# Graph attention on one core: selectors and the edge network's first layer on two halves of TensorE's rows, loop orders rewritten

**Profiler page.** One profiled execution on the slowest core, in us unless ns is written; L12 is line 12 of the kernel. 1 busy time (PEld: TensorE's weight loads), 2 busy tenths in 40 slices (PEclk: granted clock), 3 DMA queues, 4 the chain that ended last, 5 costly groups with the idle time before them and its releaser, 6 DMA issues.

```text
span 2783.1 us, 46389 instructions
## 1 busy us (share of the span) xinstructions
PE 2375.9 (85%) x12225; PEld 1637.2 (59%) x12225; DVE 2362.2 (85%) x3147; ACT 1354.1 (49%) x2644; POOL 1839.4 (66%) x1744
## 2 busy tenths in 40 slices
PE   2111589999999999999999999999999999999832
PEld 2000256666666666666666766666666666667521
DVE  7676467899999989999899989999899999999835
ACT  2100345555555555555555555555555555555411
POOL 2553277777777777777777777777777777776021
PEclk8555689999999999999999999999999999999956
DMA  8985222445454445555444544545455455455341
GB/s 246 257 203 143 69 75 78 134 150 149 149 149 147 149 141 149 147 148 147 140 149 144 149 143 146 147 146 148 141 148 147 147 147 148 147 146 148 100 130 49
DMA packets 228746, 399.33 MB, mean 143 GB/s; under 512 B 62545, under 2 KB 93061, under 8 KB 227944
## 3 DMA queue, kind: packets, MB, share of 16 engines
q1 hardware_dynamic: 165910, 277.42, 31.8%
q0 software_dynamic: 53904, 110.47, 16.5%
q10 hardware_dynamic: 8634, 8.07, 0.9%
HBM read 312.84 MB, written 82.94 MB: 142 GB/s over the span
## 4 chain that ended last, share of the span: by engine, by line
PE 74%; DVE 9%; DMA 5%; issue 5%; SPq 2%; POOL 2%; ACT 0%; DVEq 0%; POOLq 0%; ACTq 0%
PE bank L1179 15%; PE bank L1181 12%; PE bank L1180 12%; PE bank L1202 7%; PE bank L1191 7%; PE bank L1207 6%; DMA keep_c<-keep_d 3%; PE bank L1227 3%; PE bank L1259 3%; PE bank L1174 2%; PE bank L1156 2%; DVE run_c L1438 2%; DVE z_l L1684 2%; PE bank L1163 1%; PE bank L1162 1%
## 5 line engine op out<-in xcount | busy, mean ns | idle before, releaser
L791 POOL DMA_INDIRECT gathered<-xtab_d,src_g x784 | 833.6, 1063 | 346.6 <-issue 203.7
L791 POOL DMA_INDIRECT gathered<-qtab_d,dst_g x784 | 823.3, 1050 | 256.4 <-issue 234.8
L1677 DVE TENSOR_TENSOR xa_t<-bank,r_r 128x512 f32<-128x512 f32 x980 | 652.7, 683 | 149.2 <-PE bank L1202 143.1
L1179 PE MATMUL bank<-z_h,wt_h 128*128 128x512 f32 x1568 | 709.8, 453 | 12.4 <-DVE val L1706 11.4
L1181 PE MATMUL bank<-z_h,wt_l 128*128 128x512 f32 x1568 | 619.6, 395 | 0.7 <-issue 0.6
L1180 PE MATMUL bank<-z_l,wt_h 128*128 128x512 f32 x1568 | 617.4, 394 | 0.0
L1684 DVE TENSOR_TENSOR z_l<-xa_t,z_h 128x1024 fp32r<-128x1024 f32 x392 | 477.2, 1217 | 42.9 <-ACT z_h L933 41.8
L933 ACT ACTIVATE z_h<-xa_t 128x512 fp32r<-128x512 f32 x784 | 476.7, 630 | 9.4 <-DVE xa_t L1677 7.6
L1179 PEld LDWEIGHTS bank<-z_h,wt_h 128*128 128x128 f32 x1568 | 300.0, 191 | 208.4 <-issue 153.6
L1202 PE MATMUL bank<-s,sel 128*128 128x512 bf16 x980 | 349.4, 389 | 7.7 <-issue 5.7
L943 ACT ACTIVATE kq_h<-h_all 128x512 fp32r<-128x512 f32 x196 | 124.1, 633 | 458.2 <-DVE h_all L1703 458.2
(11 more groups left out here) (248 smaller groups left out, 3896.7 us busy)
## 6 DMA issues: line engine op xcount, KB each, us to landing
nrow_d<-x_r SPq DMA_DIRECT2D x196, 288.0 KB
ea<-in_ea_t SPq DMA_DIRECT2D x392, 128.0 KB
exb<-exd_d SPq DMA_DIRECT2D x196, 256.0 KB
dmb<-exd_d SPq DMA_DIRECT2D x196, 256.0 KB
ea_c<-in_ea_t SPq DMA_DIRECT2D x56, 448.0 KB
gathered<-xtab_d,src_g POOLq DMA_INDIRECT x784
gathered<-qtab_d,dst_g POOLq DMA_INDIRECT x784
keep_c<-keep_d SPq DMA_DIRECT2D x56, 112.0 KB
```

Of the source, the lines that this page charges most:

```text
L791: rows_in = pool.indirect_dma_start(rows[:, c % 4, k, :], None, table, bass.IndirectOffsetOnAxis(ap=picked[:, s, at:at + 1], axis=0))
L1179: pe.matmul(ps[:, :], wt_h[rows, w, :], high, start=start, stop=False)
L1677: dve.tensor_tensor(z[:, i, :], bank[2 + (NJ * c + i) % 2][:, :], xt[:, c % 2, :], ALU.mult).then_inc(z_ok, 1)
```

**Old kernel.**

| | before |
|---|---|
| median of 3 runs | 2789.62 us (2781.43 to 2792.14) |
| the profiled execution's own time | 2784.98 us |
| span of the profile | 2783.1 us |
| mean granted clock of TensorE | 0.921 |
| TensorE busy (matmul) | 2375.9 us, 85% |
| VectorE busy | 2362.2 us, 85% |
| ScalarE busy | 1354.1 us, 49% |
| GpSimd busy | 1839.4 us, 66% |
| share of TensorE in the chain that ended last | 74% |

**Task.**

```python
def tensor_product(x_e, sh, w, C):
    acc = sh[:, 0:1] * (x_e @ C[:, 0, :])
    for s in range(1, 9):
        acc = acc + sh[:, s:s + 1] * (x_e @ C[:, s, :])
    return acc * w

def mlp2(x, w1, b1, w2, b2):
    return jax.nn.relu(x @ w1 + b1) @ w2 + b2

wk = mlp2(edge_features, k_w1, k_b1, k_w2, k_b2)      # 64 -> 64 -> 128
wv = mlp2(edge_features, v_w1, v_b1, v_w2, v_b2)
k = tensor_product(x_dst, edge_sh, wk, Cqk).reshape(-1, H, DQK)
v = tensor_product(x_dst, edge_sh, wv, Cv).reshape(-1, H, DV)
attn = jnp.einsum('ehd,ehd->eh', q[edge_src], k)
# softmax of attn over the edges of a node, weighted sum of v, output projection
```

**Change tried.** The selectors of harmonics 1 to 8 use only rows 0 to 63 of the array, and the first layer of the edge network becomes a plain float32 matmul on rows 64 to 127, with weights and edges there alone (one copy of the edges is loaded instead of two; `edge_high` and `edge_low` are gone). A new step `halves` issues one 256-column part of `hidden` for chunk c + 2 and then two selectors for chunk c + 1. Two selectors fill one two-bank tile `ps_s`, which one VectorE product reads; there is one such tile, and `z` has a wait on the subtraction of the chunk before. `hidden` now writes the bank of the row and query transposes. The orders of the steps on TensorE, VectorE and ScalarE are new; `products` is cut into `keys` and `values`, and the keys of the last two weight chunks come before their values and have a signal of their own (`acck_ps`), which the key product waits for instead of the end of all.

```diff
-            def hidden(j, c):
-                done(pe, eal_ok, j, c)
-                past(pe, wv_ok, j, c, 1)
-                pe.matmul(ps_hw[:, :], wt_h[:, W1KV, :], ea_hl[:, c % 2, :], start=True, stop=False)
-                pe.matmul(ps_hw[:, :], wt_l[:, W1KV, :], ea_hl[:, c % 2, :], start=False, stop=True
-                          ).then_inc(hid_ps, 1)
+            def hidden(j, c, f):
+                if f == 0:
+                    landed(pe, ea_in, j, c)
+                    past(pe, qt_ok, j, c, 1)
...
+                edges = slice(f * HG, (f + 1) * HG)
+                return pe.matmul(ps_qr[:, edges], w1kv[D:P, :], ea[D:P, c % 2, edges], start=True, stop=True)
...
             def spread(j, c, i):
                 if i == 0:
                     landed(pe, s3_in, j, c)
-                if not isinstance(j, int) or c * NJ + i >= 2:
-                    done(pe, z_ok, j, c, NJ, i - 1 - NJ)
-                pe.matmul(bank[2 + (NJ * c + i) % 2][:, :], sel[:, i, :], s3[:, c % 4, :], start=True, stop=True
-                          ).then_inc(shb_ps, 1)
+                if not isinstance(j, int) or c * NS + i >= 1:
+                    done(pe, z_ok, j, c, NS, i - NS)
+                if i < 2:
+                    for k in range(2):
+                        mm = pe.matmul(ps_s[:, k, :], sel[0:D, 2 * i + k, :], s3[0:D, c % 4, :], start=True, stop=True)
+                else:
+                    mm = pe.matmul(ps_s[:, 0, :], sel[:, NINTH, :], s3[:, c % 4, :], start=True, stop=True)
+                mm.then_inc(shb_ps, 1)
...
+            def halves(j, c, f):
+                if live(j, c + 2):
+                    mm = hidden(j, c + 2, f)
+                    if f == 1:
+                        mm.then_inc(hid_ps, 1)
+                if live(j, c + 1):
+                    spread(j, c + 1, f)
+
             def body(j, c):            # TensorE
+                batch_turn(j, s, c)        # every seventh chunk
+                keys(j, c, 0)
+                values(j, c, 0)
+                halves(j, c, 0)
+                weights(j, c + 1)
+                ninth(j, c)
+                halves(j, c, 1)
+                keys(j, c, 1)
+                values(j, c, 1)
+                keys(j, c, 2)
+                keys(j, c, 3)
+                row_turn(j, c - LAG)
+                values(j, c, 2)
+                values(j, c, 3)
+                q_turn(j, c + 2)
+                spread(j, c + 1, 2)
+                scores(j, c - 1)
+                x_turn(j, c + 3)
...
             def outer(j, c, i):        # VectorE
-                dve.tensor_tensor(z[:, i, :], bank[2 + (NJ * c + i) % 2][:, :], xt[:, c % 2, :], ALU.mult
-                                  ).then_inc(z_ok, 1)
+                if i < 2:
...
+                    if not isinstance(j, int) or c >= 1:
+                        done(dve, zl_ok, j, c, NLOW, i + 1 - 2 * NLOW)
+                    both = xt[:, c % 2, :].rearrange("p (o g) -> p o g", o=1).to_broadcast([P, 2, G])
+                    dve.tensor_tensor(z[:, 2 * i:2 * i + 2, :], ps_s[:, :, :], both, ALU.mult).then_inc(z_ok, 1)
...
             def body(j, c):            # VectorE
+                sum_values(j, c - LAG)
+                outer(j, c + 1, 0)
+                key_query(j, c + 1)
+                outer_low(j, c, 1)
+                scores_low(j, c - 1)
+                outer_low(j, c + 1, 0)
+                outer(j, c + 1, 1)
+                weigh_keys(j, c)
+                weigh_values(j, c + 1 - LAG)
+                take_values(j, c)
+                outer(j, c + 1, 2)
```

More of the change, by code:

```diff
@@ L28 @@
 NF = NJ - 1
-CK, CV, W1KV = 0, NF, 2 * NF
-NW = 2 * NF + 1
+NINTH = NF
+NS = 3
+CK, CV = 0, NF
+NW = 2 * NF
+QR = 4
 H = 8
@@ L111, in gnn_two_layers @@
         w9kv = sb("w9kv", [P, O])
+        w1kv = sb("w1kv", [P, O])
         head_sel = sb("head_sel", [P, 2 * BP - H], F32R)
@@ L194, in gnn_two_layers @@
         end_b = early("end_b", [P, 4, NT], I32)
-        sel_f = early("sel_f", [SP3, NJ * P])
+        sel_f = early("sel_f", [SP3, NJ, P])
         past_end = early("past_end", [P, 2 * HG // P], I32)
@@ L239, in gnn_two_layers @@
         line_b = xa_t[:, 2 * WJ * P + PIECES:2 * WJ * P + 2 * PIECES]
-        ea2 = sb("ea2", [P, 2, G])
-        ea_hl = sb("ea_hl", [P, 2, G], F32R)
+        ea = sb("ea", [P, 2, G])
         exb = sb("exb", [P, 2, G])
@@ L256, in gnn_two_layers @@
         kq_l = sb("kq_l", [P, G], F32R)
-        qt = sb("qt", [P, 2, G])
+        qt = sb("qt", [P, QR, G])
         wv = sb("wv", [P, 2, G])
         x_flat = x_r[:, :, :].rearrange("p t d -> p (t d)")
-        z = xa_t[:, 0:NJ * G].rearrange("p (j g) -> p j g", j=NJ)
+        z = xa_t[:, 0:(NF + 1) * G].rearrange("p (j g) -> p j g", j=NF + 1)
         num = x_flat[:, 0:2 * G].rearrange("p (b g) -> p b g", b=2)
@@ L296, in gnn_two_layers, with bank_of @@
         w_two = hid[:, 0:2 * NT * H].rearrange("p (i t h) -> p i t h", i=2, t=NT)
-        bank = [ctx.enter_context(nc.psum_tensor(f"bank{i}", [P, G], F32)) for i in range(8)]
-        ps_xw, ps_hw, ps_s0, ps_s1, ps_k, ps_v, ps_qr, ps_att = bank
+        def bank_of(name):
+            return ctx.enter_context(nc.psum_tensor(name, [P, G], F32))
+        ps_xw, ps_hw = bank_of("ps_xw"), bank_of("ps_hw")
+        ps_s = ctx.enter_context(nc.psum_tensor("ps_s", [P, 2, G], F32))
+        ps_k, ps_v, ps_qr, ps_att = bank_of("ps_k"), bank_of("ps_v"), bank_of("ps_qr"), bank_of("ps_att")
+        bank = [ps_xw, ps_hw, ps_s[:, 0, :], ps_s[:, 1, :], ps_k, ps_v, ps_qr, ps_att]
         bad_step = sem("bad_step")
@@ L375, in gnn_two_layers @@
         qg_in = [sem(f"qg_in{i}") for i in range(2)]
-        eah_ok = sem("eah_ok")
-        eal_ok = sem("eal_ok")
         batch_in = sem("batch_in")
@@ L426, in gnn_two_layers @@
         acc_ps = sem("acc_ps")
+        acck_ps = sem("acck_ps")
         ninth_ps = sem("ninth_ps")
@@ L448, in gnn_two_layers @@
         ALL_CONSTS = 16 * len(CONSTS)
-        WEIGHTS = [(sel_f, a["sel"]), (headones, a["headones"]),
+        sel_by_chunk = a["sel"].rearrange("k (j m) -> k j m", m=P)
+        WEIGHTS = [(sel_f[0:SP3, :, :], sel_by_chunk), (headones, a["headones"]),
                    (wt[:, CK:CK + 4, :], a["c_k"][0:8 * D, :].rearrange("(j p) o -> p j o", p=P)),
@@ L452, in gnn_two_layers @@
                    (w9kv[0:D, :], a["c_k"][8 * D:9 * D, :]), (w9kv[D:P, :], a["c_v"][8 * D:9 * D, :]),
-                   (wt[0:D, W1KV, 0:D], a["k_w1"]), (wt[0:D, W1KV, D:P], a["v_w1"]),
-                   (wt[D:P, W1KV, 0:D], a["k_w1"]), (wt[D:P, W1KV, D:P], a["v_w1"]),
+                   (w1kv[D:P, 0:D], a["k_w1"]), (w1kv[D:P, D:P], a["v_w1"]),
                    (w2kv[0:D, :], a["k_w2"]), (w2kv[D:P, :], a["v_w2"]),
@@ L617, in load_edge @@
             def load_edge(j, c):
-                past(sp, eal_ok, j, c, 2)
+                past(sp, hid_ps, j, c, 2)
                 hold()
[L620 to L623, removed]
+                sp.dma_start(ea[D:P, c % 2, :], edges_t[:, bass.ds(group(j, c) * G, G)]).then_inc(ea_in[c % 2], 16)
+                past(sp, shb_ps, j, c, 4, NS)
                 hold()
@@ L838, in _ @@
             act.wait_ge(padded, 1)
-            act.activation(sel[0:SP3, :, :].rearrange("k j m -> k (j m)"), sel_f[:, :], ACT.Copy).then_inc(sel_done, 1)
+            act.activation(sel[0:SP3, :, :], sel_f[0:SP3, :, :], ACT.Copy).then_inc(sel_done, 1)
             act.activation(wt_h[:, :, :], wt[:, :, :], ACT.Copy).then_inc(wth_ok, 1)
@@ L912, in _ @@
             act.wait_ge(qtab_out, 16)
[L914 to L917, removed]
             def front_x(j, c):
                 done(act, xt_ps, j, c)
-                past(act, z_ok, j, c, 2, NJ)
+                past(act, z_ok, j, c, 2, NS)
                 act.activation(xt[:, c % 2, :], ps_xw[:, :], ACT.Copy).then_inc(xt_ok, 1)
@@ L926, in front_h @@
                 past(act, wv_ps, j, c, 1)
-                act.activation(hid[:, :], ps_hw[:, :], ACT.Relu, bias=b1kv[:, :]).then_inc(hid_ok, 1)
+                act.activation(hid[:, :], ps_qr[:, :], ACT.Relu, bias=b1kv[:, :]).then_inc(hid_ok, 1)
             def outer_high(j, c, i):
@@ L931, in outer_high @@
                     past(act, acc_ps, j, c, 2)
-                done(act, z_ok, j, c, NJ, i + 1 - NJ)
+                done(act, z_ok, j, c, NS, i // 2 + 1 - NS)
                 act.activation(z_h[:, c % 2, i, :], z[:, i, :], ACT.Copy).then_inc(zh_ok, 1)
@@ L936, in front_q @@
                 done(act, qt_ps, j, c)
-                past(act, kq_ok, j, c, 2)
-                act.activation(qt[:, c % 2, :], ps_qr[:, :], ACT.Copy).then_inc(qt_ok, 1)
+                past(act, kq_ok, j, c, QR)
+                act.activation(qt[:, c % QR, :], ps_qr[:, :], ACT.Copy).then_inc(qt_ok, 1)
             def scores_high(j, c):
@@ L981, in body @@
             def body(j, c):
+                s = batch_at(c, 10)
+                if live_batch(j, s):
+                    batch_turned(j, s)
+                if live(j, c + 2):
```

(172 more changed lines are left out.)

**Effect.** Run time went up by 2.0%.

The changed kernel is slower: a median of 2841.68 us (2838.87 to 2844.63, 4 runs) beside 2785.52 us for the kernel before in the same session, a ratio of 1.0201 with a 95% interval of 1.0171 to 1.023. The profiled execution's span is 2837.1 us beside 2783.1 us. In the loop, one chunk (the mean spacing of VectorE's scan `sum_values`, which runs once a chunk, over 440 to 2560 us) went from 11.56 to 11.96 us. Chunk times of the runs further down are taken in the same way over 440 to 2400 us, since the faster ones leave the loop before 2560 us.

What follows compares the result with a forecast made beforehand. The prediction took TensorE to bound the loop: about 105 us saved, 20 to 30 us of it taken back, so 2790 less about 80. It gave 2712 us, range 2668 to 2790, with a 0.76 chance of faster.

Steps and rivals of the forecast that it cites:

- TensorE is the limit: Attention loop before the change: TensorE bounds it, busy 2129 of 2160 us between 420 and 2580 us.
- The chunk of 11.5 us that was forecast from: Attention loop before the change: 196 chunks, one taking about 11.5 us, read from the 420 to 2580 us window.
- 0.5 us a chunk is removed from TensorE: Selectors and hidden layer on TensorE: overlapping row halves cut about 1.6 us a chunk to about 1.1, about 105 us in all.
- GpSimd's gathers make about 11 us a chunk, so GpSimd comes close to being the next limit: GpSimd in the loop: eight gathers of 1.07 us, about 0.39 us idle before each, without the part waiting for TensorE.
- The single-buffered selector tile costs 0.1 us a chunk: Two-bank selector tile: selector pairs wait for a 1.2 us product; 0.1 us a chunk, 20 to 30 us, estimated given back.
- The way named for a slower end: TensorE's two halves: without bfloat16/float32 overlap, 2.0 us a chunk against 1.6, about 2865 us; chance of slower 0.13.

**Why the prediction was wrong.**

**The main cause.** The change moved the limit of the loop from TensorE to GpSimd, and in the same stroke made GpSimd's gathers longer, because more of them now run into `z_l`, VectorE's 1.22 us subtraction for the low part of `z` (1.82 a chunk instead of 1.46), and earlier in it (0.43 us after its start instead of 0.65), and stand until it has ended. Gathers went from 1.06 to 1.15 us, which is 0.73 us a chunk over eight; GpSimd needs 11.9 us a chunk, and a chunk takes 11.96 us instead of 11.56 us. At their old length of 1.06 us the eight gathers would need 11.1 us, which over 196 chunks would be some 80 us less than before instead of 56 us more (an estimate from these means). With one gather of eight left out, the changed kernel took 2633 us and the kernel before 2784 us; with the subtraction cut to 8 columns and all gathers kept, the changed kernel took 2640 us. The second also shortens VectorE's own work, but the first does not. Either alone undoes the loss of 56 us and more.

**"TensorE is the limit": right for the kernel before, but too simply told.** One gather less left the kernel before at 2784 us, so GpSimd was not its limit. VectorE did have a part: with `z_l` cut to 8 columns the kernel before gained 67 us, and 0.2 us of each chunk had been a wait for VectorE's value product, which the busy share of TensorE (2129 of 2160 us) hides: a record of 0.39 us covers a spacing of 0.23 us, and the next matmul's wait with it. The chunk of 11.5 us that was forecast from agrees with the measured 11.56 us, though the 2160 us and 196 chunks it was worked from make 11.0 us; the loop runs on past that window.

**"0.5 us a chunk is removed from TensorE": right.** The halves overlap: starts 0.02 us apart, 0.22 us to the next pair. By the spacing of starts, the five selectors and the hidden pair took 1.50 us a chunk in the kernel before; in the changed one the two stretches take 0.46 and 0.57 us and the ninth selector 0.03 us, so some 0.4 us is gone. With one gather of eight left out on both sides, a chunk took 10.87 us instead of 11.59 us, 0.72 us less, and even there GpSimd set the changed kernel's pace (seven gathers of 1.215 us with 0.325 us between, and 0.1 us of copies, make 10.9 us). What the rest owes to the shorter VectorE work and to the new order was not told apart.

**"GpSimd's gathers make about 11 us a chunk, so GpSimd comes close to being the next limit": this is the step that failed.** The figure was a fair reading of the kernel before, but it was carried over to the changed kernel as a constant. There it was 11.9 us, above the 11.56 us of the old chunk. It consists of 8 x (0.94 + 0.30) us, or 10 us, which is GpSimd's own, and 1 us that gathers stood behind VectorE's instructions, which depends on when the two meet. The trace of the kernel before showed it: the shortest gathers took 0.94 us, and the mean was 1.06 us. After the change the 1 us was 1.7 us. Since the forecast put both engines at about 11 us a chunk and hoped to gain 0.4 us, 0.7 us more in the second was enough to turn the sign.

**"The single-buffered selector tile costs 0.1 us a chunk": not seen.** VectorE now waits for the selectors (354 us between 460 and 2500 us), but TensorE's waits are for the gathered query rows (166 us of 178 us in the same stretch), and with seven gathers the same tile and the same orders keep 10.87 us. A cost of 0.1 us could still hide under GpSimd's pace.

**The way named for a slower end, that bfloat16 and float32 do not overlap on the two halves, did not occur.** The kernel got slower by a way that the forecast had half in hand: it named GpSimd as the next limit, and allowed 0.1 us a chunk, 20 to 30 us, for that and the single selector tile.

What stays open: why the new order brings more gathers into `z_l`. With TensorE waiting for the last query gather of a chunk, and VectorE for TensorE, `z_l` may fall at much the same time after the gathers in each chunk: the third and fourth query gather were stretched in 59% and 80% of the chunks (1.35 and 1.41 us in the mean), the third gather of node rows in 8% (0.99 us). That the two lock in this manner is not shown; it was not tried by moving the steps.

**What to carry to other kernels.**

When an engine is freed on the critical path, ask first what the runner-up needs for one round of the loop, as busy time plus the gap between its instructions; here GpSimd waited for TensorE in 92 of 2040 us, under 5%, so a gain on TensorE much beyond that could only hand the limit to GpSimd, whatever its share of busy time. Then ask whether that need is its own: split its durations into the shortest and the rest, and look what the other engines do when a long one starts. Cutting one unit of work from the suspected engine on both sides of a change is a cheap test: it gained 209 us on one side here, and 4 us on the other.

**What the runs showed of the hardware.**

A gather issued by GpSimd that starts while VectorE runs an instruction over two SBUF tiles mostly ends 0.81 us after that instruction (0.75 us after a scan); one that starts during a product of PSUM and SBUF takes 0.94 to 0.95 us, as with VectorE idle. In both kernels what VectorE begins later during the gather hardly matters: gathers that found it idle at their start took 0.94 us in the mean.

I had not expected that a strided multiplication by a constant, put in place of the subtraction, with one SBUF input and 1.30 us long, holds gathers up as well: 2.32 us in the mean in the changed kernel, some of them beyond the next VectorE instruction, and 1.41 us in the kernel before. In the latter it also caught gathers that it had not preceded: of 136 that began with VectorE idle or in a product from PSUM, and during which only this multiplication began, 82% were stretched, to 1.60 us in the mean. The Trainium skill's section "Who interferes with whom" in "SBUF — State Buffer" says that an instruction with at most one SBUF input does not contend outside the modes that use both ports, and that a `tensor_scalar` can enter such a mode. Whether it was in one cannot be seen here: its 1.30 us are no shorter than the subtraction's 1.22 us. What the runs show is that in this form it holds gathers up.

In the changed kernel with this multiplication VectorE's own product of PSUM and SBUF for the values took 741 ns beside 678 ns, and no run here tells why.
